# Self attention and cross attention as one pipeline of 16 steps

### What is the reference?

```python
ln_out = layernorm(hidden_states, ln1_s, ln1_b)
qkv = ln_out @ w_qkv + b_qkv
q, k, v = jnp.split(qkv, 3, axis=-1)
ctx = merge_heads(attention(split_heads(q), split_heads(k), split_heads(v), ltor_mask))
x = hidden_states + ctx @ w_ao + b_ao
ln_out = layernorm(x, ln2_s, ln2_b)
q = ln_out @ w_q + b_q
k, v = jnp.split(encoder_states @ w_kv + b_kv, 2, axis=-1)
ctx = merge_heads(attention(split_heads(q), split_heads(k), split_heads(v), cross_mask))
x = x + ctx @ w_co + b_co
...
def attention(q, k, v, mask):
    scores = jnp.einsum('bhqd,bhkd->bhqk', q, k) / jnp.sqrt(jnp.float32(HD))
    scores = scores * mask - 10000.0 * (1.0 - mask)
    probs = jax.nn.softmax(scores, axis=-1)
    return jnp.einsum('bhqk,bhkd->bhqd', probs, v)
```

### What does the change do?

One `attention_phase` runs 16 steps `g`, 0 to 7 self and 8 to 15 cross, without the barrier. The weights are loaded whole, without staging buffers, into the memory where VectorE then makes their rest in place. The cross weights are fetched by transfers that GpSimd issues: q and k parts once the projections of element 7 are through with them, the v part after the v projection of element 7, the output part after the output projection of element 7. ScalarE rounds and VectorE splits three of them in units 0 to 3 of step 7 and the fourth after step 8. In the first prologue each weight part is rounded and split in turn with the work on x, q and k, the projections wait for their own part only, the stacks of k are issued by GpSimd and those of q by SyncE after two tiles of q each.

```diff
+        w_raw = sb("w_raw", [P, KT, 3 * H])
+        w_lo = sb("w_lo", [P, KT, 3 * H], F32R, at=sb.where["w_raw"])
+        wo_raw = sb("wo_raw", [P, KT, H])
+        wo_lo = sb("wo_lo", [P, KT, H], F32R, at=sb.where["wo_raw"])
...
@@ SyncE
-                load_x(0)
-                weights(0)
-                weights(1)
...
-                weights(2)
-                weights(3)
...
-                stack(0, 0, True)
-                stack(1, 0, True)
+                for c in range(4):
+                    sp.dma_start(w_part(w_raw, wo_raw, c), w_src(0, c)).then_inc(w_loaded[0][c], DMA)
...
+                for half in range(2):
+                    sp.wait_ge(qk_lo_made, 4 * half + 2)
+                    stack_half(sp, half, 0, stacked[half])
...
@@ GpSimd
+                def load_w(c):
+                    if c < 2:
+                        pool.wait_ge(qk_summed, NQK * (B - 1) + 6 + 2 * c)
+                    elif c == 2:
+                        pool.wait_ge(v_summed, NT * B)
+                    else:
+                        pool.wait_ge(o_summed, NT * B)
+                    nc.gpsimd.dma_start(w_part(w_raw, wo_raw, c), w_src(1, c)).then_inc(w_loaded[1][c], DMA)
...
+                pool.wait_ge(qk_lo_made, 4)
+                stack_half(nc.gpsimd, 0, 1, k_stacked[0])
                 make_rstd(1)
...
+                pool.wait_ge(qk_lo_made, 8)
+                stack_half(nc.gpsimd, 1, 1, k_stacked[1])
...
+                with pool.Fori(2, B - 1) as g:
+                    step(g)
+                for c in range(3):
+                    load_w(c)
+                step(B - 1, True)
+                load_rows()
+                step(B, True)
...
@@ ScalarE
-                for c in range(WCHUNKS):
-                    round_w(c)
...
-                scale_y(0)
...
+                round_w(0, 0)
+                scale_y(0, 0)
+                round_w(0, 1)
+                act.wait_ge(bqk_loaded, DMA)
+                round_qk(0, 0, 0, True)
+                round_w(0, 2)
+                for c in range(1, 4):
+                    round_qk(0, c, 0, True)
+                round_w(0, 3)
...
@@ VectorE, prologue
-                for c in range(WCHUNKS):
-                    split_w(c)
-                split_y(0)
...
+                split_w(0, 0)
+                split_y(0)
+                split_w(0, 1)
+                dve.wait_ge(bqk_loaded, DMA)
+                split_qk(0, 0, 0)
+                split_w(0, 2)
+                for c in range(1, 4):
+                    split_qk(0, c, 0)
                 norm_stats(1)
                 normalise(1)
+                dve.wait_ge(rows_loaded[0], 2 * DMA)
+                bias_v_rows(0, 0, True)
+                make_mask(0, None)
+                split_w(0, 3)
...
@@ VectorE, steps
+                        if reload and u in (1, 2, 3):
+                            split_w(1, u - 1)
...
+                step(B - 2, 0, 0, 0)
+                dve.wait_ge(bqk_loaded, 2 * DMA)
+                step(B - 1, 1, 0, 1, reload=True)
+                step(B, 0, 1, 1)
+                split_w(1, 3)
+                step(B + 1, 1, 1, 1)
...
@@ TensorE
-                pe.wait_ge(w_lo_made, WCHUNKS)
...
+                    if c < 2:
+                        pe.wait_ge(w_lo_made, 4 * a + kind + 1)
...
+                step(B - 1, 1, 1, 0)
+                step(B, 0, 1, 0)
+                with pe.Fori(B // 2, B - 1) as i:
+                    step(2 * i + 1, 1, 1, 1)
+                    step(2 * i + 2, 0, 1, 1)
+                step(G - 1, 1, 1, 1, last=True)
```

More of the change, by code:

```diff
@@ L20, with __init__, __call__, attention_phase @@
 DMA = 16
+SB_BASE = 16512
+class SbufMap:
+    def __init__(self, nc, prefix, offset=SB_BASE):
+        self.nc, self.prefix, self.offset, self.where = nc, prefix, offset, {}
+    def __call__(self, n, shape, dtype=F32, at=None):
+        size = 1 if dtype == U8 else 4
+        for d in shape[1:]:
+            size *= d
+        start = self.offset if at is None else at
+        t = self.nc.alloc_sbuf_tensor_at(f"{self.prefix}_{n}", shape, dtype, offset=start)
+        self.where[n] = start
+        self.offset = max(self.offset, (start + size + 31) // 32 * 32)
+        return t
 def counted_to(engine, value):
     return value if isinstance(value, int) else engine.to_reg(value)
-def attention_phase(nc, name, cross, x_in, x_out, context, mask, w_qkv, w_out, bias_qk, bias_v,
-                    bias_o, ln_s, ln_b):
+def attention_phase(nc, x_in, x_mid, x_out, context, masks, w_qkv, w_out, bias_qk, bias_v, bias_o, ln_s, ln_b):
+    name = "attn"
+    G = 2 * B
     NQK = 8
@@ L131, in attention_phase @@
         stacked = [sem(f"stacked{i}") for i in range(2)]
+        k_stacked = [sem(f"k_stacked{i}") for i in range(2)]
         v_summed, v_made = sem("v_summed"), sem("v_made")
@@ L139, in attention_phase, with w_src, w_part, rows @@
         o_summed, res_biased, x_made = sem("o_summed"), sem("res_biased"), sem("x_made")
-        WCHUNKS = 4
-        NCONST = 5
+        def w_src(a, c):
+            src = w_qkv[a][:, c * H:c * H + H] if c < 3 else w_out[a]
+            return src.rearrange("(k p) n -> p k n", p=P)
+        def w_part(qkv, o, c):
+            return qkv[:, :, c * H:c * H + H] if c < 3 else o[:, :, :]
+        def rows(t):
+            return t.rearrange("(j p) d -> p j d", p=P)
+        def stacked_by(g):
+            return DMA * (HALF_DMAS + STACK_DMAS * g)
+        def stack_half(engine, half, kind, done):
+            n = 2 * (2 * half + kind)
+            dst = (q_stack, k_stack)[kind]
+            blocks = ((qk_hi, qk_lo, qk_hi), (qk_hi, qk_hi, qk_lo))[kind]
+            for r, src in enumerate(blocks):
+                for i in range(HPG):
+                    engine.dma_start(
+                        dst[HD * r:HD * r + HD, 8 * half + i:8 * half + 8:HPG, :].bitcast(F32),
+                        src[HD * i:HD * i + HD, n:n + 2, :].bitcast(F32)
+                    ).then_inc(done, DMA)
         with nc.Block() as block:
@@ L160, in load_res, with load_x @@
[L160 to L172, removed]
+                def load_x(g, kind):
+                    src = x_mid[g - B] if kind else x_in[g]
+                    sp.dma_start(x_ln[:, :, :], rows(src)).then_inc(x_loaded, DMA)
@@ L238, in _ @@
[L238 to L244, removed]
+                    sp.wait_ge(scored, n_scored)
+                    for kind in range(2):
+                        stack_half(sp, half, kind, stacked[half])
+                load_x(0, 0)
+                sp.dma_start(lns[0][:, :], ln_s[0]).then_inc(ln_loaded, DMA)
@@ new lines, in _, with step @@
+                sp.wait_ge(y_lo_made, 1)
+                load_x(1, 0)
+                for half in range(2):
+                    sp.wait_ge(qk_lo_made, 4 * half + 2)
+                    stack_half(sp, half, 0, stacked[half])
+                for a, d in ((lns[1], ln_s[1]), (lnb[1], ln_b[1])):
+                    sp.dma_start(a[:, :], d).then_inc(ln_loaded, DMA)
+                sp.dma_start(bqk[1][:, :], bias_qk[1]).then_inc(bqk_loaded, DMA)
+                def step(g, kinds, first=False, last=False, more=True):
+                    if more:
+                        if kinds[2]:
+                            if kinds[1]:
+                                sp.wait_ge(c_turned, 2 * (g + 2 - B))
+                            load_c(g + 2)
+                        if kinds[1]:
+                            sp.wait_ge(c_lo_made, g + 2 - B)
+                        else:
+                            sp.wait_ge(y_lo_made, g + 2)
+                        load_x(g + 2, kinds[2])
+                    if not last:
+                        stack(0, g + 1)
+                    if not first:
+                        store(g - 1, (int(g > B) if isinstance(g, int) else kinds[0]))
+                        sp.wait_ge(stored, DMA * g)
+                        load_res(g, kinds[0])
+                    if not last:
+                        stack(1, g + 1)
+                        if more and kinds[2]:
+                            sp.wait_ge(mask_made, g + 3 - B)
+                            load_mask(masks[1][g + 2 - B])
@@ new lines, in _ @@
+                step(0, (0, 0, 0), first=True)
+                with sp.Fori(1, B - 2) as g:
+                    step(g, (0, 0, 0))
+                step(B - 2, (0, 0, 1))
+                step(B - 1, (0, 1, 1))
+                step(B, (1, 1, 1))
+                with sp.Fori(B + 1, G - 2) as g:
+                    step(g, (1, 1, 1))
+                step(G - 2, (1, 1, 1), more=False)
+                step(G - 1, (1, 1, 1), last=True, more=False)
+                store(G - 1, 1)
+                sp.wait_ge(stored, DMA * G)
@@ L304, in _ @@
                 make_rstd(0)
                 round_y(0, True)
-                if cross:
-                    round_c(0, True)
+                pool.wait_ge(qk_lo_made, 4)
+                stack_half(nc.gpsimd, 0, 1, k_stacked[0])
                 make_rstd(1)
```

(164 more changed lines are left out.)

448 lines of the change are left out of this document (203 added, 245 removed).

### What did one profiled run look like?

One profiled execution on the slowest core, in us unless ns is written; L12 is line 12 of the kernel. 1 busy time (PEld: TensorE's weight loads), 2 busy tenths in 40 slices (PEclk: granted clock), 3 DMA queues, 4 the chain that ended last, 5 costly groups with the idle time before them and its releaser, 6 DMA issues. The chain is left out here.

```text
span 2044.7 us, 32854 instructions
## 1 busy us (share of the span) xinstructions
PE 1652.8 (81%) x11072; PEld 1125.0 (55%) x11072; DVE 1221.8 (60%) x2391; ACT 994.1 (49%) x2099; POOL 294.4 (14%) x306
## 2 busy tenths in 40 slices
PE   4688888855788888837999999558988888888984
PEld 3577777744677777727888888433322322323310
DVE  4577777744588788734222221246877877877852
ACT  2465666633566666633111111004565565565664
POOL 0001111000111111012211222100111211202102
PEclk9799999977899999968999999857999998999986
DMA  4334333333344443333000010253545454455311
GB/s 144 82 89 110 102 100 99 84 115 97 106 114 116 115 117 98 83 129 114 32 31 31 31 51 22 63 144 94 136 100 124 137 122 118 111 130 118 86 34 43
DMA packets 140668, 192.83 MB, mean 94 GB/s; under 512 B 20252, under 2 KB 73636, under 8 KB 140548
## 3 DMA queue, kind: packets, MB, share of 16 engines
q1 hardware_dynamic: 140548, 191.28, 34.7%
HBM read 89.56 MB, written 42.47 MB: 65 GB/s over the span
## 5 line engine op out<-in xcount | busy, mean ns | idle before, releaser
L1703 DVE TENSOR_REDUCE style_mx<-style_ps_a 128x2 f32<-128x1024 f32 x256 | 305.1, 1217 | 50.1 <-PE style_ps_a L1907 49.6
L1581 ACT ACTIVATE style_probs<-style_ps_s 128x1024 f32<-128x1024 f32 x256 | 261.1, 1020 | 136.8 <-PE style_ps_s L1931 136.7
L1033 DVE TENSOR_TENSOR mlp_g_lo<-mlp_g,mlp_g_hi 128x512 fp32r<-128x512 f32 x64 | 50.0, 782 | 271.0 <-POOL mlp_g_hi L929 271.0
L1931 PEld LDWEIGHTS style_ps_s<-style_q_stack,style_k_stack 51*128 51x128 f32 x512 | 50.9, 195 | 284.7 <-ACT style_probs L1581 244.8
L978 ACT ACTIVATE mlp_g<-mlp_ps_h,mlp_b_col 128x256 f32<-128x256 f32 x128 | 53.6, 470 | 295.0 <-PE mlp_ps_h L1093 295.0
L1931 PE MATMUL style_ps_s<-style_q_stack,style_k_stack 51*128 51x512 f32 x512 | 136.8, 531 | 67.6 <-ACT style_probs L1581 58.8
L1093 PE MATMUL mlp_ps_h<-mlp_y_hi,mlp_w_hi 128*128 128x256 f32 x512 | 145.6, 284 | 21.0 <-DVE mlp_y_lo L1027 21.0
L373 ACT ACTIVATE self_sc<-self_sc,self_neg_max 128x256 f32<-128x256 f32 x256 | 127.0, 499 | 52.1 <-DVE self_neg_max L514 51.7
L1950 PE MATMUL style_ps_m<-style_probs,style_vv 128*32 128x512 f32 x1024 | 148.2, 653 | 0.0
L1950 PE MATMUL style_ps_d<-style_probs,style_ones 128*32 128x512 f32 x1024 | 146.5, 646 | 0.0
L373 ACT ACTIVATE cross_sc<-cross_sc,cross_neg_max 128x256 f32<-128x256 f32 x256 | 127.2, 501 | 37.0 <-DVE cross_neg_max L514 36.1
(11 more groups left out here) (225 smaller groups left out, 4074.0 us busy)
## 6 DMA issues: line engine op xcount, KB each, us to landing
style_qk_rows<-style_qk_hi SPq DMA_DIRECT2D x32, 512.0 KB, 2.8
style_q_stack<-style_qk_rows SPq DMA_DIRECT2D x32, 384.0 KB, 6.4
style_k_stack<-style_qk_rows SPq DMA_DIRECT2D x32, 384.0 KB, 9.0
self_q_stack<-self_qk_hi SPq DMA_DIRECT2D x128, 64.0 KB, 2.0
self_k_stack<-self_qk_hi SPq DMA_DIRECT2D x128, 64.0 KB, 2.0
cross_q_stack<-cross_qk_hi SPq DMA_DIRECT2D x128, 64.0 KB, 2.0
cross_k_stack<-cross_qk_hi SPq DMA_DIRECT2D x128, 64.0 KB, 2.0
mlp_stage<-in_w SPq DMA_DIRECT2D x8, 1024.0 KB, 5.5
```

Of the source, the lines that this page charges most:

```text
L1581: nc.scalar.activation(probs[:, hg % 2, 2 * m:2 * m + 2, i, :], ps_s[:, :, :], ACT.Exp, scale=SCALE).then_inc(exped, 1)
L1703: nc.vector.tensor_reduce(mx[:, 2 * (m % 2) + i, m // 2 % 4::4], ps_a[:, half_of(b, key), :, :], axis=AX.X, op=ALU.max).then_inc(turn_read, 1)
L1931: ins = nc.tensor.matmul(ps_s[:, e, :], k_stack[64 * e:64 * e + K_MAX, par, j, col:col + P], q_stack[64 * e:64 * e + K_MAX, par, j, :], st ...
```

### What were the times without the change?

| what | value |
|---|---|
| time, median of 3 runs | 2044.12 us (2039.33 to 2047.39) |
| profiled execution: its own time | 2046.52 us |
| profiled execution: span | 2044.7 us |
| PE busy / DVE busy / ACT busy | 1652.8 / 1221.8 / 994.1 us |
| POOL busy | 294.4 us |
| first scores to last scores, self | 54.0 to 420.4 us |
| first scores to last scores, cross | 500.3 to 871.7 us |

### What was predicted before the run?

Steps were taken as well filled on TensorE, VectorE and ScalarE, leaving time with no engine filled to attack: 2044 - 51 (joint) - 16 (first prologue) = 1977 us, range 1964 to 1994.

### Faster or slower?

Run time went down by 3.3%.

The changed kernel takes 1976.64 us (median of 4 runs, 1973.59 to 1982.02) where the kernel before took 2045.76 us beside it (2039.33 to 2048.97). The ratio is 0.9669, 95% interval 0.9634 to 0.9704: 69 us less. The profiled execution of after took 1973.59 us with a span of 1971.8 us, 72.9 us under the span before.

The account below looks back on a forecast made before the run.

Parts of the forecast that it names:

- the joint of the phases: Last self step's start to first cross scores: 109 us becomes about 58, saving 51 us.
- the first prologue: Work before the first scores: they pass VectorE near 39 us instead of 55.35, saving 16 us.
- The price of the weights: Added to step 7's 49 us: 7 us for three splits, about 3 for the fourth part and late arrivals.
- the earlier projections: First prologue: TensorE projects from about 14 to 15 us instead of 26.34, 11 us earlier.
- the stacks of q and k: First prologue: two issuers and q begun two tiles early make the first 24 stacks 5 to 8 us shorter.
- the fourth split of the weights: First prologue: now just ahead of the first scores, it gives 2 us back.
- the change leaves the steps alone: Inside steps, engines are well filled; a step stays at about 48.4 us.
- three named dangers: Dearer GpSimd transfers, step 7 waiting for weights, and a lower clock without pauses could eat some of the savings.
- GpSimd's transfers: Possibly dearer than SyncE's, eating several microseconds of the prologue's saving; several times as dear, about 2055 us.
- wait for its weights: Step 7 waiting for its weights would eat some of the joint's 51 us.
- a pipeline without pauses: A lower clock in the merged pipeline would eat some of the joint's 51 us.

### Why was the prediction right, and where two of its terms were not?

The forecast was 1977 us, the measured median is 1976.64. It came from 51 us saved at the joint of the phases and 16 in the first prologue.

**The main cause is the joint, and it was sized rightly.** From the start of the last self step to the first cross scores the kernel before took 109.6 us: a step with no next element to project, the drain, the barrier, 4 MB of weights loaded, rounded and split, and the first projections on an otherwise empty core, at a mean granted clock of 0.77 of the full 2.4 GHz. The changed kernel takes 58.6 us for the same stretch at 0.91, 51.0 us less. Merging the phases while keeping the old prologue gave 1994.4 against 2044.1 us, so this part alone makes 50 us. TensorE's busy time fell by 4.4 us only, so a better clock explains little of it directly: the time was idle.

**The price of the weights was nearly right: up to 10 us were forecast (7 for three splits, 3 for the fourth part and late arrivals), 11.8 measured.** A kernel without the second set of weights, which projects the cross elements with the self weights, took 48.0 us for the joint, like any step, where the changed kernel took 58.6, and 51.5 us for the first cross step, where it took 52.7. Its median is 1962.9 us, 13.8 less. Of the 10.6 us in the joint, three splits are 6.9 us of VectorE's work. VectorE also waits 2.88 us for the first rounding, since GpSimd issues the transfers of the weights at 372.90, behind a bias on the residual that it had waited 16.62 us to begin; the last products with the old q and k parts had started at 362.5. In the 10 us from 382 on TensorE is busy for 6.88 us at a granted clock of 0.72; over the joint the clock is 0.91, without the weights it is 1.00. How much an earlier issue would give back was not tried.

**The merge was needed for a part.** The new order of work in both phases, with the barrier kept, gave 2001.8 against 2044.1 us, which is 42 us. The joint was still 97.1 us, but the first cross step fell from 55.0 to 44.1. So joint and first cross step together went from 164.6 us to 141.2 by order alone, and to 111.3 with the merge: 23 of the 53 us are had without merging. Whether a still better order of the second prologue would bring more was not tried.

**The first prologue was oversized: 16 us were forecast, 11.2 measured** (VectorE's first scores at 44.16 instead of 55.35). The 16 were made of 11 for the earlier projections, some 7 for the stacks of q and k, and 2 given back for the fourth split of the weights. None of the three came out in full:

- The projections began 9.7 us earlier, at 16.68 where 14 to 15 was forecast. The first part of the weights came 1.5 us later than before (8.84 instead of 7.37), and its rounding now follows the load of ScalarE's activation table, 1.28 us, which stands behind the wait for the weights; before, it ran at 0.73.
- From there to TensorE's first scores it took 22.0 us instead of 27.7, 5.7 less. TensorE no longer stood for the k stack, 7.95 us before, and was busy for 19.9 of the 22.0 us with its products, so faster stacks could not have given much more.
- VectorE's queue had become the limit, and took 4.1 us back instead of 2: TensorE, with scores ready from 38.69 (54.02 before), waited 6.10 us for it. The queue holds the fourth split, 2.28 us, which was counted, and a normalisation that took 3.13 us where it took 1.00 before, which was not.

**That the change leaves the steps alone is the statement that failed.** It held for steps 1 to 6 (282.4 us before, 284.4 after), but step 0 fell from 54.2 to 43.2 us. In the kernel before, the residual of element 0 was loaded behind 48 stack transfers of SyncE, GpSimd wanted it before it rounded the next y, and VectorE stood 11.98 us for that y. Loading only the residual ahead of the stacks brought that kernel's step 0 to 43.6 us; with the context of the second element ahead of them too, the first cross step fell from 55.0 to 45.0 and the kernel from 2040.8 to 2022.5 us. The changed kernel loads the residual ahead of the stacks too, between two parts of the weights (a line that the cut diff leaves out), and this was credited with nothing. With the merge alone, the residual behind the stacks as before, step 0 stayed at 55.4 us. The residual was not put back by itself in the changed kernel. The wait was to be seen before the forecast: in the windows of the kernel before, the first step takes 54.2 us for 35.9 us of TensorE work where each of the next six takes 47 us for 42 (251.98 / 6), and that difference was not followed up. In the merged kernel the first cross step gained only 2.3 us: it now carries the rest of the last self element too, its output projection among it (43.4 us of TensorE work instead of 35.8), and VectorE stands 4.61 us for bias rows that GpSimd fetches late. What fetching them earlier would give was not tried.

**The total was this close partly by luck.** Of the 67 us forecast, the prologue gave 4.8 less, step 0 gave 11.0 that were not forecast and the first cross step 2.3, and everything else took 2.6 us more than before: 72.9 us between the profiled executions. The medians differ by 69.1. So the terms miss by up to 11 us and partly cancel. Runs of one kernel differ by 8 to 10 us, and the forecast was counted from a median of 2044.1 where the one measured beside the change was 2045.8; that forecast and median agree within 1 us is chance.

**Of the three named dangers one came, within what was allowed for it.** GpSimd's transfers were not dearer: it needed 4.49 us to issue eight of the stacks, 0.56 us each, where SyncE needs 2.51 for four, 0.63 each; while both issued, SyncE took 5.92 us for eight, 0.74 each. The Trainium skill, "Trainium Kernel Development and Optimization", section Key Constraints, says that issuing from several engines only saves the issuing time since all transfers run on the same 16 engines. The trace agrees as to the issuing time: GpSimd issued twelve transfers and SyncE eight between 27.88 and 34.47, 6.6 us, for which SyncE alone would need about 12.6 (an estimate from its 0.63). That the transfers share the engines no run here tests. Step 7 did wait for its weights, 2.88 us on VectorE, out of the 3 us that the forecast had for this and the fourth part. And a pipeline without pauses did not lower the granted clock: it is 0.99 in steps 1 to 6 of both kernels and in the six full cross steps; the 0.91 of step 7 follows on a stretch in which TensorE was short of work (busy for 5.4 of the first 10.2 us of the step, against 8.1 without the second set of weights, where the clock stays at 1.00).

### What carries over to other kernels?

Where two phases of the same shape follow each other, the cost of the joint is the whole distance from the last full step of one to the first full step of the other, less one step; here 109.6 us against 48. Merging them paid that back here except for the work of swapping the weights; 23 us of it, counted with the first step behind the joint, came back by a better order of the second prologue alone. Before merging, look at what stands in an in-order issuing queue behind a long run of small transfers: here one load whose data were needed only a step later, moved ahead of 48 transfers, took 10.6 us out of a step, and in a case with two such loads moving only one of them took 1.7 us out of the step and moving both 10.0. When an engine's prologue is reordered, follow each engine's queue to the first scores, and not TensorE's alone.

### What did the runs show of the hardware?

Two `tensor_scalar` operations of VectorE (128x512 float32, SBUF to SBUF) took 1.00 us together in the kernel before, and three times that where a GpSimd operation reading and writing SBUF had just begun. Timeline of the kernel before with the residual early, GpSimd and VectorE's two operations, each by itself:

```profile
49.85 2.34 POOL L290 TENSOR_TENSOR self_x_res<-self_x_res,self_bo_row 128x1024 f32<-128x1024 f32 x1
...
49.93 2.55 DVE L453 TENSOR_SCALAR self_x_ln<-self_x_ln,self_mean_var,self_rstd 128x512 f32<-128x512 f32 x1 [1.15 <-POOL self_rstd L265]
...
52.40 0.54 DVE L453 TENSOR_SCALAR self_x_ln<-self_x_ln,self_mean_var,self_rstd 128x512 f32<-128x512 f32 x1
```

GpSimd starts at 49.85 and ends at 52.19. VectorE's first operation takes 2.55 us and ends at 52.48, just behind it; the second takes 0.54 us, as each of them does elsewhere. GpSimd and VectorE begin within 0.1 us of each other because both follow the same reciprocal deviation, which GpSimd makes just before. The same pair took 3.13 us in the first prologue of the changed kernel. In the kernel with the merge alone, where GpSimd's operation comes late and falls on none of them, all 32 of VectorE's operations have a mean of 0.54 us. The Trainium skill, "SBUF — State Buffer", section Who interferes with whom, says that VectorE and GpSimd share a pair of ports as an exclusive lock and that a `tensor_scalar` can take it; whoever issues first keeps it for the whole instruction. By that rule VectorE's first operation waits for all of GpSimd's and then does its own work at full speed, to end at 52.19 + 0.54 = 52.73 (an estimate). The trace agrees to within 0.3 us, with GpSimd's durations being rough in this profile. For which port it waited no row shows.
